# An adaptive-norm transformer block on eight cores: masked maxima written straight into the transposed column, low blocks of V ahead of rotary additions, w1 subtractions moved behind the second normalization

**Profile.** The page is one execution under the profiler, slowest core; times in us unless marked ns, Lnnn a source line. Parts: engine busy times, 40 slices in busy tenths (PEclk is TensorE's granted clock), DMA queues, the critical chain, the costliest instruction groups (busy, mean ns, idle before and its releaser), DMA issues.

```text
span 129.3 us, 2453 instructions; the slowest of 8 cores (126.2 to 129.3 us)
## 1 busy us (share of the span) xinstructions
PE 109.6 (85%) x921; PEld 84.3 (65%) x921; DVE 89.0 (69%) x202; ACT 72.4 (56%) x116; POOL 70.2 (54%) x61
## 2 busy tenths in 40 slices
PE   0199789999999697979995389997978999999990
PEld 0198655878977584645673157886644888988880
DVE  1898244999559228799892987578789499991022
ACT  3971685781867997794994428799575000302000
POOL 8993307594998995173999996035994000000000
PEclk9999999999999999999999955999996799999999
DMA  3999999999960000002999999999950000000011
GB/s 103 165 311 316 279 343 337 253 288 247 355 104 10 0 0 3 0 0 65 286 290 270 313 339 328 304 319 258 268 227 4 0 0 5 0 0 0 0 41 41
DMA packets 13255, 20.92 MB, mean 162 GB/s; under 512 B 1542, under 2 KB 4870, under 8 KB 13244
## 3 DMA queue, kind: packets, MB, share of 16 engines
q1 hardware_dynamic: 13088, 20.62, 54.7%
q10 hardware_dynamic: 156, 0.14, 0.4%
HBM read 20.50 MB, written 0.26 MB: 161 GB/s over the span
## 4 chain that ended last, share of the span: by engine, by line
PE 56%; DVE 25%; ACT 8%; issue 5%; POOL 3%; ACTq 1%; DVEq 0%
PE ps L1519 9%; PE ps L350 5%; PE ps L1281 5%; PE ps L352 4%; PE ps L351 4%; PE ps L1341 4%; PE ps L1311 4%; PE ps L1374 3%; DVE max_cols L920 3%; DVE wq_lo L850 2%; POOL rot L470 2%; PE ps L1102 2%; PE ps L1121 2%; ACT wm L573 2%; DVE stats L793 2%
## 5 line engine op out<-in xcount | busy, mean ns | idle before, releaser
L464 POOL TENSOR_TENSOR wq_lo<-wq_raw,wq_hi 128x512 fp32r<-128x512 f32 x10 | 14.7, 1483 | 9.5 <-ACT wq_hi L578 9.5
L350 PE MATMUL ps<-wq_hi,h_lo 128*128 128x512 f32 x36 | 15.8, 440 | 1.2 <-POOL wq_lo L464 1.2
L352 PE MATMUL ps<-wq_hi,h_hi 128*128 128x512 f32 x36 | 14.2, 395 | 0.0
L351 PE MATMUL ps<-wq_lo,h_hi 128*128 128x512 f32 x36 | 14.1, 392 | 0.0
L673 ACT ACTIVATE probs<-ps 128x512 f32<-128x512 f32 (+1 forms) x16 | 11.1, 704 | 4.7 <-PE ps L1317 4.6
L1202 PE MATMUL ps<-silu_pad 128*128 128x128 f32 x46 | 7.5, 330 | 6.1 <-DVE silu_pad L769 6.1
L1519 PE MATMUL ps<-w,hid_t 128*128 128x256 f32 x56 | 12.4, 379 | 0.0
L1281 PE MATMUL ps<-kt,qt 128*128 128x512 f16 (+1 forms) x32 | 11.0, 358 | 1.6 <-DVE row_max L911 0.9
L1519 PEld LDWEIGHTS ps<-w,hid_t 128*128 128x128 f32 x56 | 10.5, 190 | 1.3
L1202 PEld LDWEIGHTS ps<-silu_pad 128*128 128x128 f32 x46 | 7.0, 240 | 6.5 <-DVE silu_pad L769 6.1
L530 POOL TENSOR_TENSOR w_lo<-w,w_hi_later 128x512 fp32r<-128x512 f32 (+1 forms) x9 | 9.5, 1089 | 2.5 <-ACT w_hi_later L687 2.5
(11 more groups left out here) (165 smaller groups left out, 282.2 us busy)
## 6 DMA issues: line engine op xcount, KB each, us to landing
wm<-in_wmod SPq DMA_DIRECT2D x4, 1024.0 KB, 13.7
w<-in_w1t SPq DMA_DIRECT2D x3, 1024.0 KB, 13.2
w<-in_w2t SPq DMA_DIRECT2D x3, 1024.0 KB, 17.2
wm<-in_wmod SPq DMA_DIRECT2D x4, 512.0 KB, 9.6
wq_raw<-in_qkv_w SPq DMA_DIRECT2D x2, 1024.0 KB, 12.6
xk<-in_x_keys SPq DMA_DIRECT2D x4, 256.0 KB, 5.0
wq_raw<-in_qkv_w SPq DMA_DIRECT2D x4, 256.0 KB, 9.7
ow<-in_out_w SPq DMA_DIRECT2D x1, 1024.0 KB, 10.4
```

The source lines that it names most:

```text
L350: eng.matmul(out_ap, l_lo, r_hi, start=k == 0, stop=False, skip_group_check=True)
L351: eng.matmul(out_ap, l_hi, r_lo, start=False, stop=False, skip_group_check=True)
L352: mm = eng.matmul(out_ap, l_hi, r_hi, start=False, stop=k == len(lhs) - 1, skip_group_check=True)
L464: pool.tensor_tensor(wq_lo[:, n, k, :], wq_raw[:, n, k, :], wq_hi[:, n, k, :].bitcast(F32), ALU.subtract).then_inc(s_wql_pool, 1)
```

**Starting point.**

| what | value |
|---|---|
| time, median of 3 runs | 131.42 us (131.1 to 131.83) |
| the profiled execution's own time | 131.09 us |
| its span on the slowest core (6) | 129.3 us; the other cores 126.2 to 127.9 |
| TensorE busy | 109.6 us (85%) |
| VectorE busy | 89.0 us (69%) |
| ScalarE busy | 72.4 us (56%) |
| GpSimd busy | 70.2 us (54%) |
| granted TensorE clock, mean of a core | 0.959 (core 6) to 0.987 (core 5) |

**Computes.**

```python
mod = (silu(c) @ wmod).reshape(2, 6, 1, 512)          # sa, ca, ga, sb, cb, gb
ga, gb = sign(ga) * max(|ga|, 0.25), sign(gb) * max(|gb|, 0.25)
h = layernorm(x) * (1 + ca) + sa
q, k, v = split(h @ qkv_w + qkv_b)                    # 32 heads of 16
q, k = rope(q), rope(k)
probs = softmax(q @ k.T / 4 + causal_mask)
x = x + ga * ((probs @ v) @ out_w + out_b)
h = layernorm(x) * (1 + cb) + sb
inter = h @ c1.T @ c2.T                               # rank 16, 1792 units, 56 blocks of 32
idx = argmax over each block                          # one unit a block
x = x + gb * (relu(w1[idx] . h) @ w2t[idx])
```

**Patch.** The masked maximum of a head is accumulated straight into its column of `max_cols`; `row_max`, the eight stores and their semaphore go. The constant row of the keys is -1 in place of the stores' factor of -1. The second copy of transposed queries comes after the second group of maxima in place of the first. On GpSimd each low block of V stands ahead of a rotary addition instead of behind it. From block (2, 1) on, GpSimd's low parts of w1 wait for the low parts of the second normalized rows; VectorE's w1 subtractions move back in its order, and the sum of the second gate on TensorE moves ahead of the second transposes.

```diff
-            pool.memset(kc[:, :, :, 2, 0:1], 1.0).then_inc(s_pads, 1)
+            pool.memset(kc[:, :, :, 2, 0:1], -1.0).then_inc(s_pads, 1)
...
             for u in range(KQ_UNITS):
-                rope_add(u)
                 if u < KB:
                     weights_low(*POOL_LOW[6 + u])
+                rope_add(u)
...
             for n, k in POOL_W1:
+                if (n, k) == POOL_W1_REST:          # (2, 1)
+                    pool.wait_ge(s_h2l, 2)
                 pool.wait_ge(s_w1h, KB * n + k + 1)
                 pool.tensor_tensor(w1_lo[:, k, at:at + cols], ...)
...
             def row_maximum(w):
+                if w == 0:
+                    dve.wait_ge(s_max_clear, 1)
+                if w % 4 == 0 and w >= 8:
+                    dve.wait_ge(s_t2, w // 4 - 1)
                 dve.tensor_tensor_reduce(masked[:, w % 4, 0:keys], ps[:, BANKS_A[w], COLS_A[w]], mask[:, :], 1.0, LOWEST,
-                                         ALU.add, ALU.max, row_max[:, w:w + 1]).then_inc(s_rm, 1)
-
-            def store_maxima(g):
-                dve.wait_ge(s_rm, 4 * (g + 1))
-                if g == 0:
-                    dve.wait_ge(s_max_clear, 1)
-                if g >= 2:
-                    dve.wait_ge(s_t2, g - 1)
-                dve.tensor_scalar(max_cols[:, 4 * (g % 2):4 * (g % 2) + 4, MAX_ROW], row_max[:, 4 * g:4 * g + 4], -1.0, None,
-                                  ALU.mult).then_inc(s_m, 1)
+                                         ALU.add, ALU.max, max_cols[:, w % 8, MAX_ROW:MAX_ROW + 1]).then_inc(s_rm, 1)
...
-                store_maxima(g)
-                if g == 0:
+                if g == 1:
                     copy_queries(1)
...
             w1_low(0)
             normalize_contexts(0)
             w1_low(1)
-            w1_low(2)
             copy_context_columns(0)
             normalize_contexts(1)
             copy_last_contexts()
-            w1_low(3)
+            w1_low(2)
             copy_context_columns(1)
             normalize_contexts(2)
             copy_context_columns(2)
-            w1_low(4)
+            w1_low(3)
...
             read_mod(STEPS[CB])
-            w1_low(5)
...
                 dve.tensor_tensor(h2_lo[:, ks, :], ...).then_inc(s_h2l, 1)
+            w1_low(4)
...
             dve.tensor_tensor(r_parts[second, :], ...)
+            w1_low(5)
             read_mod(STEPS[GB])
...
             def transpose_with_max(g):
-                pe.wait_ge(s_m, g + 1)
-                if g >= 1:
-                    pe.wait_ge(s_q2, g)
+                pe.wait_ge(s_rm, 4 * (g + 1))
+                if g >= 2:
+                    pe.wait_ge(s_q2, g - 1)
...
+            qkv(V[2], range(2, 3))
             scores_by_query(0)
             scores_by_query(1)
-            qkv(V[2], range(2, 3))
+            qkv(V[2], range(3, KB))
             scores_by_query(2)
-            qkv(V[2], range(3, KB))
             scores_by_query(3)
...
             mod_sums(STEPS[CB])
+            mod_sums(STEPS[GB])
             for half in range(2):
                 ...                                 # transposes of the second normalized rows
-            mod_sums(STEPS[GB])
```

More of the change, by code:

```diff
@@ L101, in adaln_block @@
         moments = sb("moments", [P, TB, 6])
-        row_max = sb("row_max", [P, H])
         max_cols = sb("max_cols", [P, 8, P], F16)
@@ L215, in adaln_block @@
         POOL_W1 = [(n, k) for n in range(NP) for k in range(KB) if (n, k) not in DVE_W1]
+        POOL_W1_REST = (2, 1)
         BANKS_T = {"k0": [4, 5], "k1": [6, 7], "k2": [4, 5], "k3": [6, 7], "q": [4, 5]}
@@ L295, in adaln_block @@
         s_rm = sem("row_maxima")
-        s_m = sem("maxima_stored")
         s_t2 = sem("q_with_max_transposed")
```

**Forecast.** TensorE was taken to bound the kernel where the change acts, with VectorE close behind. The terms 2.0 + 0.5 + 1.2 + 1.2 + 0.6 - 0.6 gave 4.9 us, from 131.4 to 126.5 us, range 123.5 to 129.6.

**Outcome.** Change in run time: -3.4%.

The changed kernel takes 128.06 us (median of 4 runs, 126.45 to 128.72) against 131.58 us for the kernel before beside it. The ratio of the two is 0.9662, with a 95% interval from 0.9567 to 0.9756. A second comparison, on the chip of three of the later experiments, gave 128.64 against 130.85 us, a ratio of 0.9838 (0.9774 to 0.9902); the ratios, unlike the medians, leave out executions in which one half of the chip ran disturbed or the time was over 1.5% above the kernel's fastest. The gain is real in both and lies between 1 and 4%. The two intervals do not meet; the last paragraphs on the prediction come back to this.

The account below looks back on a forecast made before the run.

Parts of the forecast that it names:

- the reorder ahead of the attention: Before the attention, TensorE's waits for the late V low block and second-group row maxima: 1.2 of 2.1 us gained.
- the stores' wait: In the attention, TensorE no longer waits for the stores of negated maxima: 2.0 us gained.
- the clock: Between 60 and 82 us, TensorE without the store pause may keep the full clock: 0.5 us gained.
- VectorE free of GpSimd: In the second normalization, VectorE's short operations quicken with GpSimd held back: 1.2 of 2.28 us gained.
- the gate sum: In the second normalization, the 1.92 us gate sum leaves its place behind the transposes: 0.6 us gained.
- 0.6 us for the FFN: GpSimd's and VectorE's subtractions fall into a stretch where VectorE is busy 13.70 us of 14: 0.6 us lost.
- The rival with slower time: Moved subtractions delay masked units 3 us or more, longer issue stalls eat the attention's gain: about 132.5 us; slower, chance 0.06.

**Why the prediction was right in its range and wrong in several of its steps.**

The forecast was 126.5 us, within 123.5 to 129.6, from 131.4; measured were 128.06 us against 131.58, a ratio of 0.9662 (0.9567 to 0.9756), and 128.64 against 130.85, a ratio of 0.9838 (0.9774 to 0.9902), in a second comparison.

**The main cause is the reorder ahead of the attention.** Low blocks of V before the rotary additions, the V matmuls drawn forward and the second copy of queries put off let TensorE begin the transposes of the third group of maxima at 59.42 us in place of 61.73, 2.3 us sooner on every core. With this part alone in the old kernel the ratio was 0.9845 (0.9751 to 0.9938), beside 0.9838 for the whole change on the same chip. With this part alone taken out of the new kernel it was 1.004 (0.9986 to 1.0094). On the mean of the eight cores the span was 127.0 us before, 124.3 with the whole change on that chip, 124.9 with this part alone and 126.9 without it. The prediction counted 1.2 us for it, holding that ScalarE's copies of keys would soon set the pace: this term was mis-sized by half. Scores did begin only 0.6 us sooner (49.45 against 50.02 us on the mean), but TensorE then had the V matmuls behind it and did not wait for the maxima of the second group.

**Stores: the step that failed.** The prediction counted 2.0 us for the stores' wait and 0.5 for the clock, with the sentence that the stalls at issue are something "which the change leaves alone". The wait did go, VectorE's stores no longer stood behind GpSimd (3.62 us became 0.09), and TensorE reached the sixth group of maxima 4.5 us sooner on the mean: 2.3 from the reorder, at the third group already, and 2.2 behind it, which I put down to the stores (with them put back it came 1.3 us later). But the stalls were not left alone: from 71 us on they grew from 0.87 to 2.46 us on the mean, and on the slowest core all of them together from 1.4 to 6.0 us. On the mean of the cores the wait for a store and all stalls add up to 1.3 + 2.9 = 4.2 us before, to 4.4 us after, all of it stalls, and to 2.0 + 2.2 = 4.1 us (from unrounded values) with the stores put back into the new kernel: the sum has hardly moved. With the stores put back into the new kernel the time was 0.9729 (0.9667 to 0.9791) of the kernel before, between the two comparisons of the new kernel, and the stalls on its slowest core were 1.4 us again. TensorE had stood for a store in the time in which it would otherwise have stood for its instructions. The 0.5 us for the clock has no run of its own: on the mean of the cores the clock granted between 60 and 82 us rose from 0.91 to 0.96, and between 82 and 92 us it fell from 0.96 to 0.94.

What it stands for there is set by the loads: with nearly all weight loads held until the contexts were summed, the DMA share was 0.01 between 72 and 78 us and the second and third stalls were gone on all eight cores; with w2 alone held they stayed. That the thing that comes late is TensorE's code follows from the packets of the queue that the profile calls q8 instruction, each of 16 KB, whose times the traces hold. In the ten traces there are 178 stalls at these matmuls, of 0.4 to 4.3 us, and every one ends 1.0 to 1.7 us after such a packet has landed. With nearly all loads held, the packets landed 3.4 to 5.1 us ahead of the second and third of these matmuls, and neither stalled. In the kernel before, TensorE came to the second of them late because of the store, 1.9 to 6.2 us after the packet had landed, and did not stall there. The packets themselves took 0.9 to 2.2 us; what the loads delay is their start: the second began 5.3 to 7.4 us after the first had landed while the weights were loaded, and 2.4 to 2.8 us after it with the loads held. That this queue is TensorE's is inferred from this fit. One of its packets falls in the stretch of the third stall (share of 16 engines at the end):

```profile
q1 hardware_dynamic: 1228, 1.91, 100.3%
q8 instruction: 1, 0.02, 1.0%
```

This is the view of the DMA queues of the new kernel from 79 to 85 us on core 6, and the stall in it is the last number of this row of the timeline:

```profile
83.82 1.23 PE L1336 MATMUL ps<-probs,v_sb 128*32 128x128 f32 x26 [3.19 <-issue]
```

The Trainium skill, page Runtime: NRT & Kernel Launch, section Instruction fetch mechanics, says that an engine fetches its instructions in 16 KiB blocks of 256 over a DMA queue of its own, and that crossing a block is mostly hidden. The fixed places of the stalls fit that; "mostly hidden" does not, with stalls of 0.4 to 3.2 us in the profiled execution of the changed kernel while the weights are loaded, and here the measurement decides.

**The second normalization gave less than the forecast, and the price behind it was larger.** Counted were 1.2 us for VectorE free of GpSimd and 0.6 for the gate sum. From the end of the projection to the start of the rank products, with which the FFN begins, the mean fell from 6.67 to 5.56 us, 1.1 us; on the slowest core it fell from 7.3 to 5.6, close to the forecast sum of 1.8. VectorE's operations did get shorter by 1.3 us (0.76 to 0.22 and 1.52 to 0.73), but with the w1 subtractions in their old order and all else changed the stretch takes 5.87 us, so holding GpSimd back brings 0.3 of the 1.1: this term of 1.2 was mis-sized. The place of the gate sum brings 0.2 to 0.8: with the early reorder alone, the gate sum and the subtractions in their old places, the stretch took 6.07 us, 0.2 more, and before 6.67, 0.8 more; these two kernels are the same from the projection on, so the 0.6 us between them is scatter. The clock granted between 92 and 100 us was 0.65 to 0.89 on four cores before and 0.79 on three with the reorder alone; with the sum moved it is 1.00 on all eight, in the old order of the subtractions too. Charged were 0.6 us for the FFN; from the rank products to the first product with w2 the mean rose from 12.88 to 13.77 us, 0.9 us: VectorE's own subtractions and its ordering of maxima now run beside GpSimd (0.75 us became 1.29), and TensorE waits 0.84 us for the masked units. With the old order this stretch is 12.60 us, so holding back costs 1.2 us there and returns 0.3.

The measured sum on the mean of the cores, to the last product of the FFN: 2.3 for the reorder and 2.2 for the stores, less 1.6 for later stalls, and 0.3 more up to the projection; then 1.1 for the normalization, less 0.9 in the FFN. That is 3.4 us, the 0.3 being what is left over; the traces have 124.31 and 120.85 us, 3.46. The forecast of 4.9 was high by the stalls, the normalization and the FFN, and low by the reorder. That the time came out in the range is in part luck: the reorder's 1.1 us too few made up for most of the stalls' 1.6 us.

**The rival with slower time did not come**, but both of its halves were there: the masked units came late (0.84 us) and the issue stalls ate the stores' part.

What stays open: the two comparisons of the same kernel differ by 1.8%, beyond their intervals. The stalls differ from execution to execution and core to core, and the time is that of the last of eight cores, which widens any such scatter: without the reorder the cores ran from 122.7 to 129.9 us in one execution. That is not all of the difference: between the two comparisons the slowest core's span differs by 1.4 us (125.3 and 126.7 us on the mean of the executions), the mean of the eight cores by 0.7 us (123.6 and 124.3), and where these 0.7 us come from is not known.

**What to carry to other kernels.**

A wait that a trace shows may hide another behind it: before counting it as gain, look at what the same engine waits for on the other cores and whether that is in the program's hands. A gain that moved the start of a stage on all cores arrived here for the larger part (of 2.4 us 1.8 were left at the last product, with the reorder alone); a gain inside a stage whose instructions come late behind the weight loads was paid out again. And when work of GpSimd is moved away from VectorE's critical stretch, price the stretch that it is moved to in the same way.

**What the runs showed of the hardware.**

- The read of VectorE's accumulator into one half-precision column took 0.09 us beside a GpSimd operation of 3.99 us, where a `tensor_scalar` of four values took 3.62 us.
- TensorE stood up to 4.3 us at fixed matmuls while weights were loaded at about 300 GB/s; with nearly all loads held, and a DMA share of 0.01 between 72 and 78 us, no stall of 0.35 us or more was left there from 71 us on. Each of 178 such stalls ended 1.0 to 1.7 us after a 16 KB packet of the queue q8 instruction had landed.
- On core 6 of the changed kernel the granted clock was 1.00, its upper level of 2.4 GHz, from 60 to 82 us, through a first stall of 2.43 us; from 82 to 92 us, in and behind a stall of 3.19 us, it was 0.83 on the mean, so part of that stretch ran at the lower level of 1.2 GHz.
